# A three-layer graph attention network: signals of the first feature loads, order of the index and mask preparation, and row counts of the last stores

**Trace summary.** How to read it: one execution, slowest core, us unless ns; L and a number is a source line. 1 busy time by engine, 2 the same in 40 slices (tenths; PEclk the granted TensorE clock), 3 DMA queues, 4 the chain that set the end, 5 groups by cost and what they waited for, 6 DMA issues and landing times.

```text
span 1751.9 us, 26650 instructions
## 1 busy us (share of the span) xinstructions
PE 1244.9 (71%) x8446; PEld 1198.3 (68%) x8446; DVE 915.0 (52%) x2593; ACT 380.6 (22%) x1124; POOL 1219.9 (70%) x1271
## 2 busy tenths in 40 slices
PE   7367667666666627777788787863777777778777
PEld 7356666656666527777777777752777777777776
DVE  5555555445555325555555554532666666666664
ACT  2011111111111101222122122110233333333334
POOL 3777777777777177777777777617777777777770
PEclk9986666666666658888888888875888888888888
DMA  5423333333333144444444444414444444444440
GB/s 155 140 69 76 77 76 77 75 76 76 76 77 75 50 113 120 129 128 128 129 130 129 127 130 130 118 45 117 130 133 132 131 132 133 132 133 132 131 120 7
DMA packets 114749, 188.15 MB, mean 107 GB/s; under 512 B 24533, under 2 KB 79651, under 8 KB 114576
## 3 DMA queue, kind: packets, MB, share of 16 engines
q0 software_dynamic: 53504, 139.42, 31.3%
q1 hardware_dynamic: 60282, 45.69, 8.7%
q10 hardware_dynamic: 816, 1.25, 0.3%
HBM read 175.33 MB, written 10.93 MB: 106 GB/s over the span
## 4 chain that ended last, share of the span: by engine, by line
PE 36%; POOL 25%; DVE 14%; DMA 12%; issue 10%; ACT 2%; DVEq 1%; SPq 0%; POOLq 0%; ACTq 0%
POOL mem L1643 25%; PE ps L1916 22%; DMA mem<-feats,mem 11%; PE ps L1879 3%; DVE mem L2190 2%; PE ps L1959 2%; PE ps L1938 2%; PE ps L1896 2%; DVE mem L2183 2%; DVE mem L2185 1%; PE ps L1888 1%; DVE mem L2172 1%; DVE mem L2154 1%; DVE mem L2170 1%; DVE mem L2158 1%
## 5 line engine op out<-in xcount | busy, mean ns | idle before, releaser
L1643 POOL DMA_INDIRECT mem<-feats,mem x1248 | 1212.4, 971 | 485.6 <-issue 327.8
L1916 PE MATMUL ps<-mem 128*128 128x128 f32 x4900 | 806.8, 328 | 2.0 <-DVE mem L2212 0.6
L1916 PEld LDWEIGHTS ps<-mem 128*128 128x128 f32 x4900 | 746.3, 238 | 5.4 <-issue 1.0
L1738 ACT ACTIVATE mem<-ps 128x160 f32 (+4 forms) x735 | 226.1, 308 | 997.6 <-PE ps L1916 976.9
L1896 PE MATMUL ps<-mem 128*80 128x48 f32 (+2 forms) x150 | 38.1, 350 | 404.1 <-DVE mem L2161 404.1
L1896 PEld LDWEIGHTS ps<-mem 128*80 128x80 f32 (+2 forms) x150 | 26.4, 233 | 419.1 <-DVE mem L2161 419.1
L2154 DVE TENSOR_TENSOR mem<-mem,ps 128x80 f32<-128x80 f32 (+6 forms) x99 | 20.4, 226 | 340.4 <-DMA mem<-feats,mem 333.6
L2202 DVE TENSOR_TENSOR mem<-mem,ps 128x420 f32<-128x420 f32 (+1 forms) x294 | 181.2, 660 | 8.3 <-PE ps L1905 7.4
L2212 DVE TENSOR_TENSOR mem<-mem,ps 128x4 f32 (+2 forms) x660 | 110.4, 167 | 115.4 <-ACT mem L1738 81.7
L1938 PEld LDWEIGHTS ps<-mem 128*128 128x128 f32 (+1 forms) x1200 | 152.2, 200 | 4.0
L1938 PE MATMUL ps<-mem 128*128 128x64 f32 (+3 forms) x1200 | 151.1, 282 | 0.0
(11 more groups left out here) (146 smaller groups left out, 987.0 us busy)
## 6 DMA issues: line engine op xcount, KB each, us to landing
mem<-feats,mem POOLq DMA_INDIRECT x1248
mem<-dloc_d SPq DMA_DIRECT2D x300, 52.5 KB
mem<-mask_d SPq DMA_DIRECT2D x48, 140.6 KB
mem<-mask_d SPq DMA_DIRECT2D x24, 210.9 KB
feats<-mem SPq DMA_DIRECT2D x24, 131.0 KB
feats<-mem SPq DMA_DIRECT2D x24, 130.0 KB
mem<-in_x SPq DMA_DIRECT2D x24, 64.0 KB
out<-mem SPq DMA_DIRECT2D x24, 64.0 KB
```

The costliest lines, as they stand in the source:

```text
L1643: pool.indirect_dma_start(out=rows_of(l, B, t, t + 1)[:, 0, :], out_offset=None, in_=feats[l.number], in_offset=bass.IndirectOffsetOnAxis( ...
L1738: nc.scalar.activation(o.rearrange("p (d h) w -> p d h w", h=l.H), i_, ACT.Copy).then_inc(lsem("evacuated"), 1)
L1916: last = nc.tensor.matmul(z[:, d * ZW:(d + 1) * ZW], lhsT=rows_of(l, B, 2 * p + k, 2 * p + k + 1)[:, 0, d * P:(d + 1) * P], rhs=wide_weigh ...
```

**Old kernel.**

| measured | value |
|---|---|
| median of 3 runs | 1752.99 us (1752.6 to 1756.36) |
| profiled execution: its time | 1753.78 us |
| profiled execution: its span | 1751.9 us |
| busy TensorE matmul (PE) | 1244.9 us, 71% |
| busy GpSimd (POOL) | 1219.9 us, 70% |
| busy VectorE (DVE) | 915.0 us, 52% |
| busy ScalarE (ACT) | 380.6 us, 22% |
| chain that ended last, by engine | PE 36%, POOL 25%, DVE 14%, DMA 12%, issue 10% |
| mean granted TensorE clock | 0.806 of full speed |

**Task.**

```python
def _gat(x, src, dst, W, a_src, a_dst, b, concat):
    n = x.shape[0]
    h_, c_ = a_src.shape
    h = (x @ W).reshape(n, h_, c_)
    e = (h * a_src).sum(-1)[src] + (h * a_dst).sum(-1)[dst]
    e = jnp.where(e > 0, e, 0.2 * e)
    m = jax.ops.segment_max(e, dst, num_segments=n)
    w = jnp.exp(e - m[dst])
    denom = jax.ops.segment_sum(w, dst, num_segments=n)
    alpha = w / (denom[dst] + 1e-16)
    out = jax.ops.segment_sum(h[src] * alpha[:, :, None], dst, num_segments=n)
    out = out.reshape(n, h_ * c_) if concat else out.mean(axis=1)
    return out + b
...
# x: 3125 x 128; src, dst: 53125 edges, self loops among them
h = elu(_gat(x, src, dst, W1, as1, ad1, b1, True)  + x @ s1W + s1b)   # 4 heads of 64
h = elu(_gat(h, src, dst, W2, as2, ad2, b2, True)  + h @ s2W + s2b)   # 4 heads of 64
h = elu(_gat(h, src, dst, W3, as3, ad3, b3, False) + h @ s3W + s3b)   # 6 heads of 128
return _layernorm(x + h)
```

**Modification.** The first two fifths and the rest partitions still share one semaphore; fifths 2, 3 and 4, which shared another, now each have their own, and transposes and copies wait for the fifth that they read. The weights of layer 0 go first on ScalarE's queue; fifth 0 moves to SyncE's queue, and fifth 1 behind the weights on ScalarE's. The cast of the source windows and the making of the gather indices move ahead of flags and masks on VectorE, the transposes of the source rows ahead of the last block of source scores on TensorE. The last rest store of the first table goes from SyncE to ScalarE. The last block of layers 0 and 1 is stored as 128 rows (75 of them padding) into a table of 3200 rows instead of as 53 rows; the residual load and the output store of 53 rows are split into 48 and 5.

```diff
...
     return min(NODES, N - i * NODES)
+
+
+def node_parts(i):
+
+    n = nodes(i)
+    return ((0, n),) if n % 16 == 0 else ((0, n - n % 16), (n - n % 16, n))
 
...
 
-    feats = [dram(f"feats{l.number}", (N, l.ROW)) for l in DENSE]
+    feats = [dram(f"feats{l.number}", (NP if l.number else N, l.ROW)) for l in DENSE]
     mask_d = dram("mask_d", (ETILES, MW))
...
     PE_STEPS = ("columns", "x_turned0", "x_turned1", "x_turned2", "x_scores0", "x_turned3", "x_scores1", "pair_firsts", "x_turned4", "x_scores2",
-                "x_turned5", "x_scores3", "x_turned6", "x_scores4", "src_turned", "base_row", "locals_turned", "flags_summed",
+                "x_turned5", "x_scores3", "x_turned6", "src_turned", "x_scores4", "base_row", "locals_turned", "flags_summed",
                 "node_scores", "bases_spread", "factors_turned")
-    DVE_STEPS = ("rows_cast", "consts_made", "x_vectors", "firsts", "bases_made", "local_rows", "flags_made", "src_cast", "mask_rows", "factor_rows",
-                 "indices_made", "base_row_kept", "path_known", "tables_made")
+    DVE_STEPS = ("rows_cast", "consts_made", "x_vectors", "firsts", "bases_made", "local_rows", "src_cast", "flags_made", "indices_made", "mask_rows", "factor_rows",
+                 "base_row_kept", "path_known", "tables_made")
 
...
         eng.dma_start(XI[0:XT0, c * CB:(c + 1) * CB, :], x[0:XT0 * BLKS, :].rearrange("(p k) c -> p k c", k=BLKS)[:, c * CB:(c + 1) * CB, :]
-                      ).then_inc(sem("x_in0" if c < 2 else "x_in1"), 16)
+                      ).then_inc(sem("x_in0" if c < 2 else f"x_in{c}"), 16)
 
...
         sp.dma_start(XI[XT0:XP, :, :], x[XT0 * BLKS:N, :].rearrange("(p k) c -> p k c", k=BLKS)).then_inc(sem("x_in0"), 16)
-        load_fifth(sp, 1)
+        load_fifth(sp, 0)
         for c in range(NCH - 1):
...
             sp.dma_start(table0[0:XT0, own, :], X[0:XT0, own, :]).then_inc(sem("feats0_out"), 16)
-            if c >= NCH - 2:
-                rest = slice(0, (NCH - 1) * CB) if c == NCH - 2 else own
+            if c == NCH - 2:
+                rest = slice(0, (NCH - 1) * CB)
                 sp.dma_start(table0[XT0:XP, rest, :], X[XT0:XP, rest, :]).then_inc(sem("feats0_out"), 16)
...
                 sp.wait_ge(lsem("row_scores"), 2 * (B + 1))
-                sp.dma_start(feats[l.number + 1][i * NODES:i * NODES + nodes(i), :], rowb[B % 2][0:nodes(i), 0:nxt.ROW]).then_inc(lsem(f"row_stored{B % 2}"), 16)
+                sp.dma_start(feats[l.number + 1][i * NODES:(i + 1) * NODES, :], rowb[B % 2][:, 0:nxt.ROW]).then_inc(lsem(f"row_stored{B % 2}"), 16)
             else:
                 sp.wait_ge(lsem("normalized"), i + 1)
-                sp.dma_start(out[i * NODES:i * NODES + nodes(i), :], yb[i % 2][0:nodes(i), :]).then_inc(lsem(f"out{i % 2}"), 16)
+                for r0, r1 in node_parts(i):
+                    sp.dma_start(out[i * NODES + r0:i * NODES + r1, :], yb[i % 2][r0:r1, :]).then_inc(lsem(f"out{i % 2}"), 16)
 
...
                     sp.wait_ge(lsem("residual_added"), i - 1)
-                sp.dma_start(x0[i % 2][0:nodes(i), :], x[i * NODES:i * NODES + nodes(i), :]).then_inc(lsem(f"residual{i % 2}"), 16)
+                for r0, r1 in node_parts(i):
+                    sp.dma_start(x0[i % 2][r0:r1, :], x[i * NODES + r0:i * NODES + r1, :]).then_inc(lsem(f"residual{i % 2}"), 16)
 
...
                 load_locals(B + 3)
-        sp.wait_ge(lsem("out0"), 16 * 13)
+        sp.wait_ge(lsem("out0"), 16 * 14)
         sp.wait_ge(lsem("out1"), 16 * 12)
...
         w = params[0]
-        load_fifth(act, 0)
         act.dma_start(Wt[0], w["W"].rearrange("(d p) c -> p d c", p=P)).then_inc(sem("score_weights0"), 16)
...
                           ).then_inc(sem("score_weights0"), 16)
+        load_fifth(act, 1)
         load_fifth(act, 2)
...
         keep_x_scores(NCH - 1)
+        act.wait_ge(sem("x_scored"), NCH)
+        act.wait_ge(sem("X_copied"), NCH)
+        own = slice((NCH - 1) * CB, BLKS)
+        act.dma_start(feats[0].rearrange("(p k) c -> p k c", k=BLKS)[XT0:XP, own, :], X[XT0:XP, own, :]).then_inc(sem("feats0_out"), 16)
         act.wait_ge(sem("pe_prep"), pe_count("bases_spread"))
...
                 pe.wait_ge(sem("x_in0"), 48)
-            else:
-                pe.wait_ge(sem("x_in1"), 48)
+            elif k in (2, 3, 5):
+                pe.wait_ge(sem(f"x_in{min(k, NCH - 1)}"), 16)
             if k >= 2:
...
         turn_x(6)
-        pe.wait_ge(sem("x_scored"), 2)
-        score_x(4)
         pe.wait_ge(sem("dve_made"), dve_count("src_cast"))
...
         last.then_inc(sem("pe_prep"), 1)
+        pe.wait_ge(sem("x_scored"), 2)
+        score_x(4)
         pe.wait_ge(sem("dve_made"), dve_count("bases_made"))
...
                 v.wait_ge(sem("x_in0"), 48)
-            if c == 2:
-                v.wait_ge(sem("x_in1"), 48)
+            if c >= 2:
+                v.wait_ge(sem(f"x_in{c}"), 16)
             v.tensor_copy(X[:, c * CB:(c + 1) * CB, 0:P], XI[:, c * CB:(c + 1) * CB, :]).then_inc(sem("X_copied"), 1)
...
         v.tensor_tensor(dlR, own, wide(lowest, 2, [CR, NCH, P]), ALU.subtract).then_inc(sem("dve_made"), 1)
+        v.wait_ge(sem("src_rows"), 16 * NCH)
+        v.wait_ge(sem("src_end_rows"), 64)
+        v.tensor_copy(sRF, sR).then_inc(sem("dve_made"), 1)
         link(v, v.tensor_tensor(dR48, own, dRF[:, :, 2 * EXT:2 * EXT + P], ALU.is_equal))
...
         v.tensor_reduce(flags[0:CR, 1:2], outside, axis=AX.XY, op=ALU.max).then_inc(sem("dve_made"), 1)
-        v.wait_ge(sem("src_rows"), 16 * NCH)
-        v.wait_ge(sem("src_end_rows"), 64)
-        v.tensor_copy(sRF, sR).then_inc(sem("dve_made"), 1)
+        v.wait_ge(sem("pe_prep"), pe_count("src_turned"))
+        v.tensor_copy(idx, ps[1][:, 0:ETILES]).then_inc(sem("dve_made"), 1)
         link(v, v.tensor_tensor(ne, dRF[:, :, 0:RUN - 1], dRF[:, :, 1:RUN], ALU.not_equal))
...
         v.tensor_tensor(fR, eqR, ne[:, :, EXT:EXT + P], ALU.mult).then_inc(sem("dve_made"), 1)
-        v.wait_ge(sem("pe_prep"), pe_count("src_turned"))
-        v.tensor_copy(idx, ps[1][:, 0:ETILES]).then_inc(sem("dve_made"), 1)
         v.wait_ge(sem("pe_prep"), pe_count("base_row"))
...
                 dep("hidden", v.tensor_tensor(red[0:n, :], t, e, ALU.max))
-                v.wait_ge(lsem(f"residual{i % 2}"), 16 * (i // 2 + 1))
+                v.wait_ge(lsem(f"residual{i % 2}"), 16 * (i // 2 + len(node_parts(i))))
                 y, m, r = ysum[i % 2][0:n, :], moment[i % 2][0:n, :], rstd[i % 2][0:n, :]
```

**Outcome.** New time over old: 0.9946, so faster.

The changed kernel takes 1745.92 us (median of 6 runs, 1742.45 to 1748.17), against 1755.32 us of the kernel before (median of 6 runs, 1752.6 to 1758.88). The ratio is 0.9946 with a 95% interval of 0.993 to 0.9962, which is 6.7 to 12.3 us of 1755.32. The forecast was 1745 us.

The account below looks back on a forecast made before the run. The prediction took the whole kernel to wait at three joints, the first gather and the ends of layers 0 and 1; 2.5 us, 5 us and 0.5 us for the output's store sum to 8 us, 1753 to 1745 us, range 1741 to 1749.5.

Parts of the forecast that it names:

- The start: Up to the first gather at 34.68 us: signals, load order and a queue for the rest store gain about 2.5 us.
- The first two steps: At the start: early turns (1.10 us) and scores (2.11 us) take 3.2 us off; fifth 1 behind the weights loses 0.7 us.
- the third step: At the start: the last table store moves with the last scores, the rest store's own queue is worth a few tenths.
- The ends of layers: Last stores of layers 0 and 1: 128 rows land in about 2.5 us, not 5.08 us; 2.5 us gained twice, 5 us.
- The output's last store: End of the kernel: splitting the store costs an issue and saves a little of its landing, counted as 0.5 us gained.
- The sum: Whole kernel: start, ends of layers and output store together gain 8 us, from 1753 to 1745 us.
- The way to slower: Fifth 1 lands late, turns start 2 us later, padded store still takes 5 us: about 1756 us; chance of slower 0.03.

Follow-up runs that it names:

- the start alone: The changed kernel with all stores and the residual load of 53 rows as before; 1752.92 us against 1755.34 us, ratio 0.9992.

**Why the prediction was right.**

**The cause.** The kernel became faster by 9.4 us of medians (1755.32 to 1745.92 us; by the interval 6.7 to 12.3 us) because three waits on which everything behind them hangs became shorter (the wait for the first gather, and the wait for the last store of layer 0 and of layer 1), and the end as well. In the traces the first gather starts 2.81 us earlier, the two ends of layers are 3.05 and 3.15 us shorter, and the rest behind the last normalization 0.87 us, 9.88 us in all. The two ends of layers, so the stores of 128 rows in place of 53, are 6.2 us of it. The layers themselves didn't change: their sum was 2.6 us longer in the trace of the changed kernel than in that of the kernel before, but it scatters by as much among kernels that differ only at these waits.

**The start, forecast 2.5 us, measured 2.81 us.** The node features come in five column blocks, the fifths 0 to 4. The forecast held that with a signal for each of fifths 2 to 4 one group of turns (transposes) and one of scores would run before the last features land, 3.2 us, that fifth 1 behind the weights would cost 0.7 us of it, and that the last rest store of the table on a queue of its own would give a few tenths. The first two steps held. The third group of turns starts at 11.73 us instead of 14.46 us. With one shared signal for fifths 2 to 4 put back the first gather starts at 34.97 us instead of 31.87 us: the signals are 3.10 us. With the order of the first loads put back it starts at 31.40 us: that order costs 0.47 us in this pair of traces, where 0.7 us was forecast.

The few tenths of the third step are not shown. From the third turns to the first gather the changed kernel takes 20.14 us and the kernel before 20.22 us; but with the 128-row stores as the only change, so with the same start as before, it takes 19.77 us. The other moves are lost in that scatter, which also bears on the start as a whole: with the old start the first gather came at 34.68 and 34.23 us in two traces, with the new one at 31.66 to 31.92 us in three, a gain of 2.3 to 3.0 us. Indices ahead of the masks, and the index turns ahead of the last scores, could bring little. Already in the kernel before the indices were written at 32.95 us, 1.73 us ahead of the first gather, which waits for the stores of the table too; the last of these lands only after the last scores.

**The ends of layers, forecast 2.5 us each, measured 3.05 and 3.15 us.** The forecast was that the last store of a layer, 53 rows, is slow by its number of rows or shape and not by its bytes, and that 128 rows would land in about 2.5 us. The mechanism held: the 53-row store took 5.08 us by its number of rows. This term was sized a little too small. The forecast took the landing of a 128-row gather, 2.52 us, as the price of a 128-row store; the stores landed in 2.03 and 1.94 us. With the stores of 128 rows as the only change they landed in 2.11 and 2.09 us and the ends of layers were 2.97 and 3.00 us shorter. Stored as 64 rows the block landed in 2.00 us, and as 48 and 5 rows 1.68 us after the first issue; so padding to 128 rows isn't what makes it fast, but a number of rows that shares out over the DMA engines. The forecast also read the wait as one in which nothing else runs; in fact TensorE was busy for 3.42 of the 5.20 us from 599.50 us on, but no gather could start before the store had landed, so the sum did not suffer.

The reason why shows in the traffic. The 53 rows start at 16 to 24 GB/s with under a tenth of the 16 DMA engines busy; the 128 rows reach 378 GB/s with nine tenths busy. In the records of single packets, the 53 packets of the last store of layer 0 run one after another, never two at once, for 3.82 us; the 128 packets overlap and take 0.52 us. The Trainium skill, page "DMA: Bandwidth & Descriptors", section "Why a DMA increments its semaphore by 16 and not by 1", says that a transfer is spread over the largest number of engines, at most 16, that divides the outermost sizes of both sides; 53 is a prime, which leaves one engine, while 48, 64 and 128 give 16 and 5 gives 5. By that rule, the traces agree: 53 packets one at a time and 5.08 us for 53 rows, overlapping packets and 2.00 us for 64. Numbers of rows other than 5, 48, 53, 64 and 128 were not run.

**The output's last store, forecast 0.5 us, measured 0.87 us.** The forecast was that a second issue costs a little less than the faster landing saves. Split into 48 and 5 rows, the time behind the last normalization was 1.99 to 2.06 us in four traces; with 53 rows at once it was 2.78 to 2.87 us in three. The cause is the same: the 53 packets of 512 bytes run one after another in 1.30 us in the kernel before, and as 48 and 5 rows in 0.44 us in the changed kernel.

**The sum.** The forecast was a gain of 8 us and a time of 1745 us; the waits and the end together gave 9.88 us and the runs 1745.92 us. That the level came out this close is partly chance: the forecast started from 1753 us, and further runs put the kernel before at 1755.3 us.

**The way to slower did not come.** The forecast's strongest way to slower needed fifth 1, behind the weights, to land with the last features, at 14.4 us, and to hold up all turns. It landed at 9.24 us; the first turns did start later, at 9.38 us instead of 6.45 us, but the third group, which the chain had waited for, still came earlier. And it needed the store of 128 rows to stay at 5 us; it landed in 2.03 us.

**What stays open.** The stores of 128 rows alone were clocked at 4.2 us of medians (interval 1.1 to 6.1 us), where the ends of layers show 6.0 us and the first gather came 0.45 us earlier; the start alone at 2.4 us (interval 0.9 us slower to 3.7 us faster), where the first gather came 2.8 us earlier. With the 0.87 us that the traces show for the output, the parts clocked by themselves come to 7.5 us against 9.4 us together. The intervals are wide enough for that; a small giving back in the layers, of some 2 us, is neither shown nor ruled out. The split of the last residual load, in layer 2, was not tried by itself.

**What to carry to other kernels.**

Where everything waits for one last small transfer, look at its number of rows before its bytes: 53 rows took 5.08 us, 64 or 128 rows 2.0 us, and 48 and 5 rows as two transfers were as quick. Where several loads share a counter, the first reader waits for the last load; a signal for each part was worth 3.1 us here without a byte less being moved. To read a gain of half a per cent, cut the span at the waits that separate the stages: the waits repeated to within half a us here while the stages between scattered by several. A term of a few tenths can't be read even so from one pair of traces.

**What the runs showed of the hardware.**

A store of 53 rows of 1040 or 1048 bytes took 2.5 times as long to land as one of 128 rows, 5.08 us against 2.03 and 1.94 us, and the same block as 64 rows took 2.00 us. The packets of the 53-row store ran one after another, 53 in 3.82 us in layer 0, while the 128 packets of the store padded to 128 rows overlapped and were through in 0.52 us.

The length of layer 0, with the same instructions, ran from 564.85 to 572.35 us over seven profiled executions. Its mean granted TensorE clock between 100 and 600 us was 0.68 in the shortest and 0.63 in the longest, but 0.64 in one of 565.22 us.
